# Windowed attention with routed experts on one core: the plain prefix sums move to split single-pass values, two scratch buffers change homes, and the opening and last turn get a new order

### Which function is being tuned?

```python
def _genetic_fitness(g):
    dot = jnp.einsum('bhid,bhjd->bhij', g, g)
    nrm = jnp.linalg.norm(g, axis=-1)
    corr = dot / (nrm[..., :, None] * nrm[..., None, :] + 1e-08)
    corr = jnp.nan_to_num(corr, nan=0.0, posinf=1.0, neginf=-1.0)
    corr = (corr * m + 1.0) / 2.0            # m: 1 where i - 128 <= j <= i
    denom = jnp.mean(corr, axis=3) + 0.5
    sum_inv = jnp.sum(1.0 / denom, axis=2, keepdims=True)
    weighted = corr * (1.0 / (denom * sum_inv))[..., None]
    return jax.nn.softmax(weighted * m + (1.0 - m) * NEG, axis=-1)
...
xn = _layernorm(x)
# attention: softmax weights @ v, then @ Wo.T + bo
# FFN: for each expert e, its first C = 256 chosen tokens:
#   y[tok] += (silu(xg @ W1[e]) * (xg @ W3[e])) @ W2[e] * w
# and the shared expert: z = silu(xn @ Ws1) * (xn @ Ws3) @ Ws2
return x + attention(xn) + y + z
```

### What does the change do?

1. `plain` multiplies float32r copies of the masks (`causal_r`, `behind_r`) with the values split in `value_high` and `value_low`: four matmuls instead of three; the counts are made once for each sequence slot, in the opening, from `ones_r`, and kept.
2. A new step `halves` on POOL makes the split for each sequence of each chunk: one copy of 256 columns and two subtractions of 128 columns. In the opening it waits for the end of the routing, whose buffers `value_high` and `value_low` now lie over.
3. `hidden_hi0` and `hidden_hi1` trade homes with `hidden_lo1` and `hidden_lo2`. So `high.0` waits for the first quarter of `squares` to be read instead of for all four and for `unit_turned`, and each of the others waits for its own quarter.
4. `head_order` and `last_order` are new. In the opening `silu.0`, `glu.0` and `high.0` stand ahead of `damp.3`; the square root of the norms (`rest_roots`) comes later.

```diff
+        value_high = [sb(f"value_high{s}", [P, SEQ_TILES, D], f32r) for s in range(SEQS)]
+        value_low = [sb(f"value_low{s}", [P, SEQ_TILES, D], f32r) for s in range(SEQS)]
...
+        hidden_hi = [sb(f"hidden_hi{i}", [P, CHUNK], f32r) for i in range(2)]
         hidden_lo += [sb(f"hidden_lo{i}", [P, CHUNK], f32r) for i in range(1, 3)]
-        hidden_hi = [sb(f"hidden_hi{i}", [P, CHUNK], f32r) for i in range(3)]
+        hidden_hi.append(sb("hidden_hi2", [P, CHUNK], f32r))
...
+            "halves": (2.40, SEQS),
...
         head_order = (
...
-            "gate_rows.0.2 log_rows.0.1 out_bias.0.1 piece_rest.5.1 log_rows.1.1 correlate.0.1 up1.0.1 "
-            "correlate.1.1 gate_rows.0.1 log_rows.2.1 damp.4.1 score.1.1 gate_rows.1.1 route_c.0.1 "
-            "build.1.1 window.3.1 gate_rows.2.1 keep_values.2.1 window.4.1 silu.0.1 split.8.1 "
...
+            "window.0.1 gate_rows.0.1 split.6.1 out_bias.0.1 piece_rest.4.1 up1.0.1 damp.2.1 score.0.1 "
+            "expose.0.1 silu.0.1 correlate.0.1 window.1.1 gate_rows.1.1 piece_rest.5.1 split.7.1 up1.1.1 "
+            "glu.0.1 log_rows.1.1 square_genes.3.1 correlate.1.1 gate_rows.2.1 up3.1.1 high.0.1 "
+            "piece_rest.6.1 silu.1.1 damp.3.1 gate_rows.3.1 up1.2.1 glu.1.1 damp.4.1 sum_squares.2.1 "
...
         last_order = (
...
-            "mix_keep.3 high.15 mix_turn.3 down.13 low.15 down.14 high.16 sum_keep.3 denominator.1 low.16 "
-            "fit.1 down.15 weigh.1 down.16 y_keep.0 attend.1 attend_keep.1 add_attended.1 add_keep.1 "
-            "finish.0 finish_keep.0 store.0 ")
...
+            "square.31 mix_corr.7 low.14 high.15 mix_square.7 up3.16 mix_keep.3 low.15 mix_turn.3 down.13 "
+            "sum_keep.3 denominator.1 glu.16 fit.1 down.14 gate.16 weigh.1 down.15 high.16 low.16 "
+            "attend.1 attend_keep.1 down.16 add_attended.1 y_keep.0 add_keep.1 finish.0 finish_keep.0 "
+            "store.0 ")
...
+                    if kind == "halves":
...
+                        nc.gpsimd.tensor_copy(value_high[s][:, :, :], values[:, rows, :]).then_inc(value_high_kept.sem, 1)
+                        pool.wait_ge(value_high_kept.sem, value_high_kept.after(c, k))
+                        for t in range(SEQ_TILES):
+                            last = nc.gpsimd.tensor_tensor(low[t], whole[t], high[t].bitcast(f32), ALU.subtract)
+                        last.then_inc(halved.sem, 1)
...
                     if kind == "high":
 
-                        if k == 0 and opening:
+                        if k < 2 and opening:
+                            act.wait_ge(norm2_ready, k + 1)
+                        if k == 2 and opening:
                             act.wait_ge(unit_turned, 1)
-                            act.wait_ge(norm2_ready, CHUNKS)
...
-                        nc.scalar.activation(plain[k][:, :, :, :].rearrange("p a b c -> p (a b c)"),
-                                             TB[:, 0:SEQ_TILES * HEADS * (HD + 1)],
+                        if opening:
+                            nc.scalar.activation(plain[k][:, :, :, HD].rearrange("p t h -> p (t h)"),
+                                                 TB[:, SEQ:SEQ + SEQ_TILES * HEADS], ACT.Copy)
+                        nc.scalar.activation(plain[k][:, :, :, 0:HD].rearrange("p t h d -> p (t h) d"),
+                                             TB[:, 0:SEQ].rearrange("p (m d) -> p m d", d=HD),
                                              ACT.Copy).then_inc(tb_read["plain"].sem, 1)
...
                     if kind == "low":
 
-                        if k == 0 and opening:
-                            dve.wait_ge(unit_turned, 1)
+                        if k in (1, 2) and opening:
+                            dve.wait_ge(norm2_ready, k + 2)
...
                     if kind == "plain":
-                        pe.wait_ge(built.sem, built.after(c, k))
+                        pe.wait_ge(halved.sem, halved.after(c, k))
                         take_tb()
...
-                        nc.tensor.matmul(TB[:, 0:W], causal[:, :], v9[0], start=True, stop=True,
-                                         skip_group_check=True)
-                        nc.tensor.matmul(TB[:, W:2 * W], behind[:, :], v9[0], start=True, stop=False,
+                        high, low = value_high[k], value_low[k]
+                        both = TB[:, 0:SEQ].rearrange("p (t d) -> p t d", d=D)
+                        nc.tensor.matmul(both, causal_r[:, :], high[:, :, :], start=True, stop=False,
                                          skip_group_check=True)
-                        nc.tensor.matmul(TB[:, W:2 * W], causal[:, :], v9[1], start=False, stop=True,
-                                         skip_group_check=True).then_inc(tb_written["plain"].sem, 1)
+                        nc.tensor.matmul(both, causal_r[:, :], low[:, :, :], start=False, stop=False,
+                                         skip_group_check=True)
+                        nc.tensor.matmul(TB[:, D:SEQ], behind_r[:, :], high[:, 0, :], start=False, stop=False,
+                                         skip_group_check=True)
+                        last = nc.tensor.matmul(TB[:, D:SEQ], behind_r[:, :], low[:, 0, :], start=False, stop=True,
+                                                skip_group_check=True)
```

More of the change, by code:

```diff
@@ L96, in windowed_attention_and_routed_experts @@
         PART = 3 * CHUNK_TILES
-        prob = sb("prob", [P, PART, EXPERTS])
-        equal, ranked = (sb(name, [P, PART, EXPERTS], bf16) for name in ("equal", "ranked"))
-        chosen = sb("chosen", [P, TILES, EXPERTS], bf16)
+        with ExitStack() as top_ctx:
+            prob = top_ctx.enter_context(nc.sbuf_tensor("prob", [P, PART, EXPERTS], f32))
+            equal, ranked = (top_ctx.enter_context(nc.sbuf_tensor(name, [P, PART, EXPERTS], bf16))
+                             for name in ("equal", "ranked"))
+            chosen = top_ctx.enter_context(nc.sbuf_tensor("chosen", [P, TILES, EXPERTS], bf16))
+        value_high = [sb(f"value_high{s}", [P, SEQ_TILES, D], f32r) for s in range(SEQS)]
+        value_low = [sb(f"value_low{s}", [P, SEQ_TILES, D], f32r) for s in range(SEQS)]
         half_log = sb("half_log", [P, TILES, HEADS])
@@ L105, in windowed_attention_and_routed_experts @@
         ones = sb("ones", [P, P])
-        causal = sb("causal", [P, P])
-        behind = sb("behind", [P, P])
+        ones_r = sb("ones_r", [P, HEADS], f32r)
+        causal_r, behind_r = (sb(name, [P, P], f32r) for name in ("causal_r", "behind_r"))
         ones_b = sb("ones_b", [P, P], bf16)
@@ L122, in windowed_attention_and_routed_experts @@
         corr = [sb(f"corr{i}", [P, QUAD, BANDS * P]) for i in range(2)]
+        causal, behind = (corr[0][:, h, 0:P] for h in range(2))
         corr2 = [sb(f"corr2_{i}", [P, QUAD, BANDS * P]) for i in range(2)]
@@ L266, in windowed_attention_and_routed_experts @@
                     at = 7.68
+                if kind == "halves" and k == 1:
+                    at = 7.71
                 if kind == "correlate":
@@ L437, in windowed_attention_and_routed_experts @@
         built = Count("built", SEQS)
+        value_high_kept = Count("value_high_kept", SEQS)
+        halved = Count("halved", SEQS)
         scored, damped = Count("scored", CHUNK_HEADS // 2), Count("damped", CHUNK_HEADS)
@@ L587, in chain @@
                 pool.wait_ge(filled, n[0])
-            for count in (windowed, gated_done, biased, built):
+            for count in (windowed, gated_done, biased, built, value_high_kept, halved):
                 pool.sem_inc(count.sem, count.per)
@@ L599, in _ @@
                                     pattern=[[-1, P]], channel_multiplier=1).then_inc(made, 1)
+            pool.wait_ge(made, 3)
+            nc.gpsimd.tensor_copy(causal_r[:, :], causal[:, :]).then_inc(filled, 1)
+            nc.gpsimd.tensor_copy(behind_r[:, :], behind[:, :]).then_inc(filled, 1)
+            nc.gpsimd.tensor_copy(ones_r[:, :], ones[:, 0:HEADS]).then_inc(filled, 1)
+            n[0] += 3
             chain(nc.gpsimd.memset(ones_b[:, :], 1.0))
@@ L661, in run @@
                         nc.gpsimd.tensor_copy(key_log[s][:, :, :], half_log[:, rows, :]).then_inc(built.sem, 1)
+                    if kind == "halves":
+                        s = k
+                        if opening:
+                            pool.wait_ge(gates_ready, 2)
+                        pool.wait_ge(built.sem, built.after(c, k))
+                        pool.wait_ge(tb_written["plain"].sem, tb_written["plain"].after(c, k - SEQS))
+                        whole, high, low = ([part.rearrange("p (h s d) -> p h s d", s=2, d=HD) for part in parts] if i else parts
+                                            for i, parts in enumerate((
+                            [v32[s][:, t, :, :].rearrange("p h (s w) -> p h s w", w=16)[:, :, 0:3:2, 0:HD] for t in range(SEQ_TILES)],
+                            [value_high[s][:, t, :] for t in range(SEQ_TILES)],
```

(30 more changed lines are left out.)

### Where does the old version spend its time?

How to read it: one execution, slowest core, us unless ns; L and a number is a source line. 1 busy time by engine, 2 the same in 40 slices (tenths; PEclk the granted TensorE clock), 3 DMA queues, 4 the chain that set the end, 5 groups by cost and what they waited for, 6 DMA issues and landing times. The chain is left out here.

```text
span 323.7 us, 8243 instructions
## 1 busy us (share of the span) xinstructions
PE 284.5 (88%) x2225; PEld 204.1 (63%) x2225; DVE 270.4 (84%) x537; ACT 256.8 (79%) x602; POOL 228.7 (71%) x384
## 2 busy tenths in 40 slices
PE   0474829999999999899999989999999899999983
PEld 0374715666767677667676767676767677776652
DVE  3789973999979989888989888979898887898872
ACT  2478786999999788789689969896899698886920
POOL 5307675899888657688589749895897499674920
PEclk9999676999999999799999999999999999999996
DMA  6938170846886457367745662558468657534100
GB/s 182 364 111 200 36 163 0 188 106 190 203 240 190 142 176 219 118 162 184 218 106 150 192 189 76 153 171 215 121 138 202 151 115 189 169 105 96 34 0 32
DMA packets 31377, 48.52 MB, mean 150 GB/s; under 512 B 4080, under 2 KB 11760, under 8 KB 31344
## 3 DMA queue, kind: packets, MB, share of 16 engines
q1 hardware_dynamic: 31344, 48.14, 55.3%
HBM read 44.58 MB, written 3.54 MB: 149 GB/s over the span
## 5 line engine op out<-in xcount | busy, mean ns | idle before, releaser
L686 POOL TENSOR_TENSOR xT<-xT,up_stage 128x512 f32<-128x512 f32 x64 | 89.8, 1404 | 24.9 <-DVE xT L1133 23.1
L675 POOL TENSOR_SCALAR_AFFINE_SELECT damp<-damp 128x256 f32<-128x256 f32 x128 | 65.1, 508 | 37.4 <-ACT damp L810 37.0
L851 ACT ACTIVATE corr<-corr 128x384 f32<-128x384 f32 x128 | 64.8, 517 | 12.8 <-DVE corr L1112 12.8
L1112 DVE SCALAR_TENSOR_TENSOR corr<-damp,S 128x384 f32<-128x384 f32 x128 | 66.6, 547 | 9.9 <-POOL damp L677 4.3
L1448 PE MATMUL H<-x_hi,up_hi 128*128 128x512 f32 (+1 forms) x136 | 62.8, 462 | 9.3 <-ACT xT L866 4.5
L808 ACT ACTIVATE damp<-row_log,key_log 128x256 f32<-128x256 f32 x128 | 64.3, 503 | 3.7 <-POOL key_log L661 1.5
L1101 DVE TENSOR_TENSOR hidden_lo<-xT,hidden_hi 128x512 fp32r<-128x512 f32 x68 | 60.8, 896 | 1.8 <-ACT hidden_hi L842 1.7
L1133 DVE TENSOR_TENSOR xT<-xT,H 128x512 f32<-128x512 f32 x68 | 46.3, 681 | 17.4 <-PE H L1450 12.3
L1450 PE MATMUL H<-x_hi,up_lo 128*128 128x512 f32 (+1 forms) x136 | 54.6, 402 | 0.0
L1449 PE MATMUL H<-x_lo,up_hi 128*128 128x512 f32 (+1 forms) x136 | 54.3, 399 | 0.0
L866 ACT ACTIVATE xT<-H 128x512 f32<-128x512 f32 x68 | 40.2, 591 | 15.1 <-PE H L1450 10.7
(11 more groups left out here) (194 smaller groups left out, 424.5 us busy)
## 6 DMA issues: line engine op xcount, KB each, us to landing
row_log<-logs_dram SPq DMA_DIRECT2D x32, 512.0 KB, 5.6
up_stage<-gates_dram SPq DMA_DIRECT2D x128, 128.0 KB, 4.6
key_query<-planes_dram SPq DMA_DIRECT2D x48, 128.0 KB, 3.5
planes_dram<-planes SPq DMA_DIRECT2D x4, 512.0 KB, 3.7
x<-tokens_in SPq DMA_DIRECT2D x4, 256.0 KB, 4.4
tokens_out<-x SPq DMA_DIRECT2D x4, 256.0 KB, 2.3
up_stage<-up_in SPq DMA_DIRECT2D x2, 384.0 KB, 6.0
corr<-up_in SPq DMA_DIRECT2D x2, 384.0 KB, 7.0
```

The lines of the kernel that those rows point to most:

```text
L675: nc.gpsimd.affine_select(out=t[:, 0:3:2, :], in_=t[:, 0:3:2, :], compare_op=ALU.is_ge, fill=outside, base=0, pattern=[[0, 2], [1, P]], ch ...
L686: nc.gpsimd.tensor_tensor(hidden[hidden_slot[k]], hidden[hidden_slot[k]], gate_row[slot][:, :], ALU.mult).then_inc(gated_done.sem, 1)
L851: nc.scalar.activation(corr2[g % 2][:, h, :], corr[g % 2][:, h, :], ACT.Square, scale=0.5).then_inc(squared2.sem, 1)
L1112: nc.vector.scalar_tensor_tensor(out=corr[g % 2][:, h, :], in0=damp[k % T_RING][:, :, :].rearrange("p a b -> p (a b)"), scalar=1.0, in1=S[ ...
```

### What were the times without the change?

| what | value |
|---|---|
| time, median of 3 (lowest to highest) | 322.42 us (321.81 to 325.37) |
| the profiled execution's own time / its span | 325.42 / 323.7 us |
| PE busy | 284.5 us (88%) |
| VectorE (DVE) busy | 270.4 us (84%) |
| ScalarE (ACT) busy | 256.8 us (79%) |
| GpSimd (POOL) busy | 228.7 us (71%) |
| mean granted clock of PE | 0.959 |

### What was predicted before the run?

TensorE was taken to bound the kernel from about 60 us to the last turn, with the opening the large term to gain. Sum: 322.4 - 3 - 1.5 + 1 - 0.5 = 318.4 us, range 313.5 to 323.0.

### What happened to the run time?

Slower: a run takes 0.54% more time than it did.

The changed kernel takes 324.20 us (median of 22 executions, 321.94 to 328.22) against 322.04 us before (22 executions beside them, 320.97 to 325.37). The ratio is 1.0054, 95% interval 1.0031 to 1.0076: slower by half a per cent. The forecast of 318.4 us and its range, 313.5 to 323.0, both miss.

The account below looks back on a forecast made before the run.

Parts of the forecast that it names:

- 3 us from the opening: Opening: silu expected 5 to 7 us earlier; about half survives, as ScalarE's work only changes place: 3 us saved.
- The strongest way to the other side: ScalarE and GpSimd limit the opening, splits stall TensorE in the loop: about 326 us; slower by over 1% had chance 0.10.
- 1.5 us from the prefix sums: Prefix sums: four single passes instead of six save 0.25 us, 8 times, 2 us, of which perhaps 1.5 us count.
- 1 us lost to the splits: GpSimd: a split costs about 1.7 us, 13 us in all, mostly in slack; delayed windows or gates cost 1 us.
- 0.5 us at the end: End of the last turn: a serial chain behind the last mixing matmuls; reordering gives 0 to 1 us, say 0.5.

### Why was the prediction wrong?

**The main cause.** SyncE works off all transfers in one list, in order. The new order of the opening puts the rows of gates 7 and 8 of the second chunk, which POOL multiplies in, behind the first store of the outputs, and that store waits for the last addition of the first chunk. So the rows start at 139.6 us, the gating of pair 7 waits 3.2 us for them, where before it waited for no transfer, and the first loop turn takes 67.3 us for 65.1. Two comparisons show that these rows cost time. With the two rows made late in the kernel before, and nothing else, it took 325.83 us, ratio 1.0103 (1.0072 to 1.0135), with a first turn of 67.7 us. In the changed kernel with the last store of the planes moved forward, the ratio was 1.0038 (1.0005 to 1.0070) with the rows behind the outputs and 0.9959 (0.9925 to 0.9992, 322.30 us) with the rows ahead of them, and the change as made has 1.0054 (1.0031 to 1.0076). So their place is worth 0.8 to 1.0%, some 3 us, in either kernel. In that run with the rows ahead the changed kernel is 0.4% faster than before; a kernel that differs from it only in one more store of 512 KB, moved one entry back, had 1.0018 (0.9979 to 1.0057), so a gain is not certain.

Of the 9.0 us that POOL waits for gate rows in that turn, only those 3.2 us are for the two moved rows. The longest wait, 3.7 us at gate 10, comes behind a second change of the same list: the last store of the planes (512 KB, from which keys and queries are loaded) is now its last entry, and SyncE stands 6.0 us (2.7 before) for it ahead of the loop. Moving that store forward alone cut the wait at gate 10 to 1.8 us, raised that at gate 7 to 4.8 us, and won no time clear of noise. Moving the rows alone ahead, with the store left last, was not run in the changed kernel.

The Trainium skill says in "DMA: Bandwidth & Descriptors", section "Anatomy of one DMA — SWDGE (gpsimd) path", that DMA engines do not wait on semaphores and any such wait happens on the issuing sequencer before dispatch. The trace agrees for transfers issued by SyncE: SyncE stood 7.7 us at the store, for the addition, and the rows started 0.94 us behind the start of that store, though they need nothing of it.

**"3 us from the opening": the step that failed.** I reasoned that the earlier silu (5 to 7 us forecast, 5.6 us measured) would survive by half, because ScalarE's work only changes place. Two things were left out. First, I read the new list for the compute engines only and put the cost of the transfers at nothing. The diff shows `gate_rows.7.2` behind `store.0.1`, and I did not follow it; it cost the 3 us above. Second, ScalarE was not the only limit. The 8th first matmul of an up projection starts 9.4 us earlier than before, the 20th, at 78 us, only 3.4 us, and the 47th, at 138 us, no earlier. From 50 to 80 us PE idles 4.05 us where it idled 0.38 us; VectorE ends 3.0 us of these waits and ScalarE 0.9 us. VectorE was busy 27.6 of those 30 us (25.7 before); which step in its list holds the others up was not isolated. At the end of the opening no gain can be shown: it came 2.1 us earlier than before in the profiled executions (141.2 for 143.3), but at 140.4 us in another execution with the old opening, and between 137.2 and 142.9 us in five others with the new one. The strongest way to the other side that I named, that ScalarE and POOL limit the opening, is part of what happened, with VectorE in POOL's place; its price of 326 us stood for damping and windows pushed back, not for transfers.

**"1.5 us from the prefix sums": the saving is there, the net is not.** Four single passes were put at 0.25 us under the old group, 2 us in all. Inside the loop a group takes 0.41 us for 0.75 us, so it saves 0.34 us, more than forecast. The first two, in the opening, also make the counts and save nothing, so all eight together save 0.8 us. None of it shows in the length of a turn, for the reason in the next point.

**"1 us lost to the splits": too low.** A split takes 1.3 us of POOL, not 1.7, but it delays the windows that VectorE's correlations wait for. The second loop turn shows this best, since it has no late rows: those waits are 4.0 or 4.1 us with the splits and 1.7 us without, in the old order and in the new one. With the new order that turn took 66.1 to 66.3 us in the four profiled kernels with new prefix sums and splits, and 65.7 and 65.9 us in the two without; in the old order it took 65.6 us with them, and 65.3 and 65.5 us without. So the new prefix sums lengthen such a turn by 0.2 to 0.4 us in the profiles, although its two groups of prefix sums take 0.7 us less of PE. In whole times this is not settled: with new orders and homes alone the ratio was 1.0025 (0.9992 to 1.0058), with the prefix sums too 1.0054 (1.0031 to 1.0076), and the intervals overlap. In the old order the prefix sums cost 2.2% (1.0188 to 1.0247), because in that opening PE stood 3.2 us for the splits and had a lower granted clock from 80 to 100 us (0.93 and 0.90, for 1.00); part of that is where the splits were put in that run.

**"0.5 us at the end".** The last turn took 46.6 us for 47.1. Over the other profiled kernels it took 45.9 to 47.5 us with the new order and 46.2 and 47.4 us with the old one, so no gain from the reordering can be shown.

**What stays open.** Executions of the changed kernel spread over 6.3 us, those of before over 4.4 us. In the two profiled executions with the new order and the old prefix sums, ScalarE waits 3.0 and 4.2 us for log rows near 124 us; in that of the changed kernel it does not. Starting a 512 KB store later, so that it did not run beside the store of the gates, did not narrow the spread (5.9 us for 5.2), so the cause is not known. With the rows ahead the first turn takes 66.5 and 65.8 us, against 65.1 before. The splits are the likeliest cause of what is left, since the old order with the new prefix sums alone has 66.1 us, but it was not isolated.

### What carries over to other kernels?

When a list orders several engines at once, read the new one for every engine by itself, the issuer of transfers first: there an entry that waits holds back all behind it, and the price shows up later and on another engine, here in a loop that was not reordered. Check for each transfer what stands ahead of it and what that waits for. An earlier start is worth only what the other engines can follow: here PE's lead fell from 9.4 to 3.4 us within 30 us, while PE waited 4 us for VectorE and ScalarE.

### What did the runs show that was not expected?

- A pair of gate-row transfers (128 KB each), whose median from issue to landing is 4.4 us, took 7.2 us from start to use (139.56 to 146.72) behind a 256 KB store and 512 KB of log rows, with the next pair and 512 KB of planes started after it, and 8.2 us with the planes ahead of it as well (136.09 to 144.29).
- Only transfers' order changed between two kernels whose other engines ran identical lists, and the time moved by 1.0%.
- In the opening the granted clock was 1.00 from 40 to 50 us with PE busy 7.61 of 10 us, where it had been 0.72 with PE busy 3.56. In another execution with the old opening the clock was 0.50 there with PE busy 6.39, and that opening ended before both, at 140.4 us for 143.3 and 141.2.
